# A GRU step with 1 - z made by ScalarE as the sigmoid of the negated argument, and the row copies placed after tanh

### What is the reference?

```python
def step(h, xs):
    xzt, xrt, xht = xs
    z = jax.nn.sigmoid(xzt + h @ U_z + vz)
    r = jax.nn.sigmoid(xrt + h @ U_r + vr)
    hh = jnp.tanh(xht + r * h @ U + vh)
    h_new = (1.0 - z) * h + z * hh
    return (h_new, h_new)
```

### Which lines change?

ScalarE makes zc itself, directly from z's sum in PSUM by a sigmoid with the scale negated, just ahead of z. VectorE's operation for zc goes away, so its work on kept waits for ScalarE's zc; its work on the gain waits for z and tanh. ScalarE's copies of finished rows, which stood between z and tanh, come after tanh. The counts of the semaphore `dv` go from five to four a step.

```diff
                             act.wait_ge(z_mm, t + 1)
+                            act.activation(zc[:], gate(Z_, par, st), ACT.Sigmoid, scale=-INV2).then_inc(zc_done, 1)
                             act.activation(z[:], gate(Z_, par, st), ACT.Sigmoid, scale=INV2).then_inc(z_done, 1)
+                            act.wait_ge(c_mm, t + 1)
+                            act.activation(th[:], gate(C_, par, st), ACT.Tanh, scale=INV2).then_inc(t_done, 1)
                             if 2 <= st < 6:
                                 if st == 2:
                                     act.wait_ge(tile_mm, c + 1)
...
                                 p = rows_piece(par, st - 2)
                                 if st == 5:
                                     p.then_inc(row_done, 1)
-                            act.wait_ge(c_mm, t + 1)
-                            act.activation(th[:], gate(C_, par, st), ACT.Tanh, scale=INV2).then_inc(t_done, 1)
...
-                            dve.wait_ge(dv, 5 * t + 1)
+                            dve.wait_ge(dv, 4 * t + 1)
                             dve.tensor_tensor(rhl[:], rh[:], rhh[:], ALU.subtract).then_inc(rh_lo, 1)
 
-                            dve.wait_ge(z_done, t + 1)
-                            dve.tensor_scalar(zc[:], z[:], -1.0, 1.0, ALU.mult, ALU.add).then_inc(dv, 1)
-                            dve.wait_ge(dv, 5 * t + 2)
+                            dve.wait_ge(zc_done, t + 1)
                             dve.tensor_tensor(kepth[:], zc[:], Hf[:], ALU.mult).then_inc(kept_hi, 1)
                             dve.tensor_tensor(kept[:], zc[:], Hf[:], ALU.mult).then_inc(dv, 1)
-                            dve.wait_ge(dv, 5 * t + 3)
+                            dve.wait_ge(dv, 4 * t + 2)
                             dve.tensor_tensor(keptl[:], kept[:], kepth[:], ALU.subtract).then_inc(kept_lo, 1)
 
+                            dve.wait_ge(z_done, t + 1)
                             dve.wait_ge(t_done, t + 1)
```

More of the change, by code:

```diff
@@ L830, in stage_gru @@
         kept_hi, kept_lo, gain_hi, gain_lo = (s.sem(n) for n in ("kept_hi", "kept_lo", "gain_hi", "gain_lo"))
-        tile_mm, lg_read, row_done, init = s.sem("tile_mm"), s.sem("lg_read"), s.sem("row_done"), s.sem("init")
+        zc_done, tile_mm, lg_read, row_done, init = s.sem("zc_done"), s.sem("tile_mm"), s.sem("lg_read"), s.sem("row_done"), s.sem("init")
         def cols(step):
@@ L1041, in _ @@
                                     .then_inc(done, 1)
-                            dve.wait_ge(dv, 5 * t + 4)
+                            dve.wait_ge(dv, 4 * t + 3)
                             dve.tensor_tensor(gainl[:], gain[:], gainh[:], ALU.subtract).then_inc(gain_lo, 1)
@@ L1046, in _ @@
                             dve.tensor_tensor(Hf[:], gain[:], kept[:], ALU.add).then_inc(dv, 1)
-                            dve.wait_ge(dv, 5 * t + 5)
+                            dve.wait_ge(dv, 4 * t + 4)
                             dve.tensor_tensor(hl[par][:, :, cols(st)], Hf[:], hh[par][:, :, cols(st)], ALU.subtract)\
```

### What does the profiler show before the change?

The page is one execution under the profiler, slowest core; times in us unless marked ns, Lnnn a source line. Parts: engine busy times, 40 slices in busy tenths (PEclk is TensorE's granted clock), DMA queues, the critical chain, the costliest instruction groups (busy, mean ns, idle before and its releaser), DMA issues. The chain is left out here.

```text
span 1494.7 us, 45561 instructions
## 1 busy us (share of the span) xinstructions
PE 1334.3 (89%) x19021; PEld 980.1 (66%) x19021; DVE 1107.7 (74%) x4418; ACT 552.7 (37%) x1409; POOL 283.7 (19%) x262
## 2 busy tenths in 40 slices
PE   6899996069899999999999999952999999999996
PEld 3344442024588888888888888841678668668766
DVE  7668993957488888888888888887675675675672
ACT  0357755444232322222222222220343444444442
POOL 0000000038000000000000000002453554455423
PEclk9899998579755555555555555555999999999999
DMA  6000000043200000000000000032242563354213
GB/s 205 1 1 0 1 1 0 0 117 124 86 11 10 11 11 11 11 11 13 11 11 10 11 11 11 11 97 87 54 114 36 112 113 66 80 114 90 55 21 36
DMA packets 50825, 66.23 MB, mean 44 GB/s; under 512 B 9056, under 2 KB 40960, under 8 KB 50496
## 3 DMA queue, kind: packets, MB, share of 16 engines
q0 software_dynamic: 16176, 23.70, 9.8%
q1 hardware_dynamic: 32608, 37.31, 7.7%
q10 hardware_dynamic: 1840, 2.36, 0.4%
HBM read 42.90 MB, written 20.45 MB: 42 GB/s over the span
## 5 line engine op out<-in xcount | busy, mean ns | idle before, releaser
L883 PE MATMUL gru_ps_g<-ffn_R 128*128 128x128 f16 x1584 | 357.1, 275 | 3.3 <-PEq L637 3.3
L1326 PE MATMUL ex_ps_f<-ex_xg,all_ewh_fc 128*128 128x512 f16 (+1 forms) x768 | 206.1, 345 | 0.5 <-DVE ex_xg L1399 0.5
L1341 PE MATMUL ex_ps_y<-all_ewl_pj,ex_Gh 128*128 128x256 f16 x640 | 174.5, 273 | 0.0
L1341 PE MATMUL ex_ps_y<-all_ewh_pj,ex_Gl 128*128 128x256 f16 x640 | 174.4, 273 | 0.0
L1341 PE MATMUL ex_ps_y<-all_ewh_pj,ex_Gh 128*128 128x256 f16 x640 | 174.4, 273 | 0.0
L1282 POOL DMA_INDIRECT out_dram<-ex_y,all_sidx x80 | 124.6, 1557 | 218.1 <-ACT ex_y L1383 215.9
L1370 ACT ACTIVATE ex_gel<-ex_ps_f,all_fcb 128x512 f32<-128x512 f32 (+1 forms) x192 | 118.0, 615 | 112.0 <-PE ex_ps_f L1326 112.0
L883 PEld LDWEIGHTS gru_ps_g<-ffn_R 128*128 128x128 f16 x1584 | 147.1, 105 | 3.6 <-POOLq L859 3.6
L980 ACT ACTIVATE gru_r<-gru_ps_g 128x32 f32<-128x32 f32 x256 | 50.4, 197 | 252.6 <-PE gru_ps_g L900 252.6
L1326 PE MATMUL ex_ps_f<-ex_xg,all_ewl_fc 128*128 128x512 f16 (+1 forms) x384 | 132.7, 346 | 0.0
L1423 DVE SCALAR_TENSOR_TENSOR ex_Gl<-ex_gel,ex_Gh 128x512 f16<-128x512 f32 (+1 forms) x192 | 115.8, 603 | 6.6
(11 more groups left out here) (216 smaller groups left out, 3186.7 us busy)
## 6 DMA issues: line engine op xcount, KB each, us to landing
all_wst_fc<-in_c_fc_dram SPq DMA_DIRECT2D x8, 1024.0 KB, 6.3
all_wst_pj<-in_c_proj_dram SPq DMA_DIRECT2D x8, 1024.0 KB, 10.4
state_rows<-gru_rows SPq DMA_DIRECT2D x33, 128.0 KB, 1.7
lg_xin<-in_xT_dram SPq DMA_DIRECT2D x8, 512.0 KB, 7.0
dn_xin<-in_xT_dram SPq DMA_DIRECT2D x8, 512.0 KB, 4.1
out_dram<-dn_rows SPq DMA_DIRECT2D x8, 512.0 KB, 3.0
out_dram<-all_cst SPq DMA_DIRECT2D x20, 64.0 KB, 1.6
ex_got<-state_rows,all_gidx POOLq DMA_INDIRECT x80, 4.1
```

Source lines behind the costliest of these rows:

```text
L883: ins = pe.matmul(o, w, x, start=(m == 0 and j == 0), stop=True, skip_group_check=True)
L1326: ins = pe.matmul(ps_f[u % RFC][:, 0:nt * P], w, x, start=(n == 0), stop=(n == 3 * K - 1))
L1341: ins = pe.matmul(ps_y[t % 2][:, 0:D], x[gb][:, k, cs], w[p][1][:, k], start=(n == 0), stop=(n == 3 * HM - 1))
```

### How long did it take before?

| | us |
|---|---|
| median of 3 runs | 1498.19 |
| lowest and highest run | 1496.78, 1499.47 |
| the profiled execution's own time | 1496.47 |
| its span in the trace | 1494.7 |
| busy in the span: PE, PEld, DVE, ACT, POOL | 1334.3, 980.1, 1107.7, 552.7, 283.7 |

### What happened to the run time?

The kernel now needs 1.4% more time.

| | us |
|---|---|
| the changed kernel, median of 4 runs | 1516.9 (1516.33 to 1517.8) |
| the kernel before, median of 4 runs, the three above among them | 1497.49 (1496.34 to 1499.47) |
| ratio | 1.0136, 95% interval 1.0122 to 1.0151 |

A forecast was written before the change was run, and what follows sets the result against it. The prediction took the GRU's loop through four engines as the bound and expected a gain only in each tile's first step: 1498.2 - 1.9 = 1496.3 us, between 1492.5 and 1500.0, with chance 0.62 for within 0.2%.

The forecast's parts named there:

- The rival that was named and set aside: VectorE's gain: a second semaphore wait costs 0.03 in each of 256 steps, 7.7 us, giving 1504 us; slower by over 0.2%: 0.13.
- the step that failed: VectorE's gain: z is done long before tanh, so its wait is passed while VectorE has nothing else to do.
- The expected gain of 1.9 us: TensorE, a tile's first step, logits matmuls between kept's parts: earlier kept gives back 0.06 in 32 tiles, 1.9 us.
- The loop over gain, r, r * h, tanh and gain: GRU steps: this loop through four engines bounds the time; neither z nor kept lies on it if TensorE finishes kept in time.
- TensorE's wait for kept: TensorE, ordinary step: kepth 0.21 earlier shrinks its wait there, but the wait only moves to the gain.
- seven steps in eight: The GRU's steps other than a tile's first: no change in time expected, the gain's chain being as long as before.

### Why was the prediction wrong?

**The cause.** The changed kernel is 1.36% slower because the gain, VectorE's z * tanh on the path of every step, got a second wait, and the late one of the two, for tanh, stands in a wait instruction ahead of the gain, in 256 records of the trace. Then the gain starts 0.10 us after tanh's end instead of 0.03: some 0.07 in each of 256 steps, 17.5 us together. The delay also brought the gain behind GpSimd's copy of the next input columns in the last step of 30 tiles, 30 x 0.127 = 3.8 us. Two runs show the first from both sides, and the second goes and comes with it: with only the order of those two waits swapped in the changed kernel the time was 1496.46 us, against 1496.32 of the kernel before in 25 runs, and with only the second wait added to the kernel before it was 1520.22 us.

**How it works.** With the late wait on the operation itself the gain starts 0.03 after tanh's end; with it in an instruction ahead, 0.10. The trace has that instruction's own record: it starts 0.036 after tanh's end, takes 0.021, and the gain starts 0.045 behind its end. With the waits swapped, the instruction ends 0.32 before the gain starts, and nothing is lost. What fills the 0.045 the runs do not show. That an operation is handed on only after a wait instruction ahead of it has passed, as the expectation for the swapped waits has it, was the author's assumption; it agrees with both orders, but no run took that time apart.

**The rival that was named and set aside.** The prediction had as its strongest other side that a second wait on the gain costs 0.03 in each of 256 steps, 1504 us, and gave slower a chance of 0.13. The place was the right one, but the size was 0.07, and it is not a second wait as such that costs: with the two swapped it cost nothing. The reason for doubting this rival was the step that failed: that z is done long before tanh, so its wait is passed while VectorE has nothing else to do. With it the sum put the second wait at nothing, and the runs showed 17.5 us, or 21.3 with what followed. The reason holds only if z's wait stands ahead of tanh's among the instructions, as it does in the source. In the trace of the changed kernel tanh's comes first. A cost of this kind was already in the trace of the kernel before: TensorE's start on the gain in a tile's first step came 0.12 after VectorE's end where 0.06 is usual, and that place has two waits.

**The expected gain of 1.9 us.** The prediction read that 0.12 as TensorE being held by the routing logits' matmuls between the parts of kept, (1 - z) * h, and expected an earlier kept to give 0.06 back in 32 steps. This was wrong: kept came earlier and the gain to the next r stayed at 0.947 there. With TensorE's two waits swapped in the kernel before, and the matmuls left alone, it fell to 0.890 and the time to 1493.97 us, a ratio of 0.9987 (0.9977 to 0.9996). The 1.9 us, 32 x 0.058, exist, but belong to the order of the waits.

**What was right.** The loop over gain, r, r * h, tanh and gain does set the step, and zc is not on it: its other links, the last step of a tile aside, are the same within 0.004 us before and after. kepth, kept's high part, starts 0.23 after ScalarE's start on zc, as forecast. TensorE's wait for kept went away and came back ahead of the gain, as forecast; in the groups of weight loads of the GRU's stretch, the idle time (behind the second bar) ahead of kepth and of the gain's high part, before and then after:

```profile
L894 PEld LDWEIGHTS gru_ps_g<-gru_gainh,ffn_R 128*128 128x128 f16 x2048 | 75.1, 105 | 0.8
...
L894 PEld LDWEIGHTS gru_ps_g<-gru_kepth,ffn_R 128*128 128x128 f16 x2048 | 74.5, 106 | 27.4
```

```profile
L894 PEld LDWEIGHTS gru_ps_g<-gru_kepth,ffn_R 128*128 128x128 f16 x2048 | 94.8, 110 | 0.0
L894 PEld LDWEIGHTS gru_ps_g<-gru_gainh,ffn_R 128*128 128x128 f16 x2048 | 74.7, 105 | 47.9 <-issue 20.5 <-DVE gru_gainh L1040 0.2
```

27.4 us went from kepth, and 47.1 came ahead of the gain. (The loads of kepth themselves took 20 us longer, 94.8 after 74.5, so these two figures alone do not balance the 21.7 us by which the GRU's loop grew.) Without the misplaced wait, with the wait for z moved to an operation of kept, the change gives 1495.64 us against 1496.32 of the kernel before, a ratio of 0.9998 (0.9988 to 1.0007): nothing, as the prediction said of seven steps in eight.

### What carries over to other kernels?

Where an operation on the critical path waits for two semaphores, look in the trace's records which of them stands on the operation itself; here 0.07 us a step hung on its being the one that comes last. Naming the late one first in the source did that here, and hanging the early one on an earlier operation that waits for nothing did it as well. When a change adds a wait to an operation on a loop, reckon with a cost each pass until the records show otherwise (0.07 us on VectorE and 0.06 on TensorE here), and when a hop between two engines is longer in one place than elsewhere, count its waits before blaming the work around it.

### What did the hardware show that was not expected?

A late wait in an instruction of its own cost 0.069 us on VectorE (0.230 to 0.298 from tanh's start to the gain's) and 0.058 us on TensorE (0.948 to 0.890 from the gain to the next r in a tile's first step, when the late wait was put on the matmul), while an early wait in that instruction cost nothing on VectorE (0.229 to 0.230). The timeline and the list of waits show no row for the wait instruction: its time appears there as idle time of the engine that tanh ended. The view of its source line alone shows it, 256 times 21 ns.

VectorE's operation for the gain's high part, 128x32 elements from two inputs, took 0.19 us alone, 0.39 to 0.40 where it started 0.04 to 0.05 behind a GpSimd copy of 0.40 us, in 30 steps of the changed kernel, and 0.19 where it started 0.02 to 0.03 ahead of one, in the same 30 steps of the kernel before. In each of the first 30 it ended 0.04 behind the copy: the operation that started at 705.99 ended at 706.38, the copy at 706.34. The copy that started 0.02 behind the gain's high part took 0.43, against 0.40 where it started first. So a delay of 0.07 on the loop came with 0.13 more, 1.208 to 1.335 from the gain to the next r, where it let GpSimd go first.
